# The attention mask as one row of the low-part keys, with a second copy of the queries and two query buffers in place of three

**Profile.** The page is one execution under the profiler, slowest core; times in us unless marked ns, Lnnn a source line. Parts: engine busy times, 40 slices in busy tenths (PEclk is TensorE's granted clock), DMA queues, the critical chain, the costliest instruction groups (busy, mean ns, idle before and its releaser), DMA issues.

```text
span 2082.4 us, 32589 instructions
## 1 busy us (share of the span) xinstructions
PE 1936.3 (93%) x10356; PEld 1478.9 (71%) x10356; DVE 1325.8 (64%) x3457; ACT 822.7 (40%) x2021; POOL 250.6 (12%) x181
## 2 busy tenths in 40 slices
PE   2687999999999999999999999989999999999985
PEld 2465777677777778777777777777787777776763
DVE  4674666576675676657766666756665676656553
ACT  1214444533344343434434433443435344355440
POOL 1003110111103010111102011020201111021000
PEclk9798999989998999989999999989999899999997
DMA  6550000000000000000000000000000000000000
GB/s 199 62 121 10 1 3 3 14 1 3 6 1 15 3 4 4 4 12 4 3 4 15 1 6 4 1 15 4 4 3 15 1 3 4 3 4 3 3 3 6
DMA packets 24329, 30.07 MB, mean 14 GB/s; under 512 B 2694, under 2 KB 19110, under 8 KB 24134
## 3 DMA queue, kind: packets, MB, share of 16 engines
q1 hardware_dynamic: 21616, 23.86, 5.2%
q10 hardware_dynamic: 1942, 2.11, 0.3%
q0 software_dynamic: 576, 1.71, 0.3%
HBM read 18.23 MB, written 9.44 MB: 13 GB/s over the span
## 4 chain that ended last, share of the span: by engine, by line
PE 84%; issue 5%; DVE 3%; DMA 1%; ACT 1%; POOL 0%; DVEq 0%; SPq 0%; POOLq 0%; ACTq 0%
PE attn_out L1283 12%; PE ring L1168 10%; PE scores L1262 8%; PE ring L1320 7%; PE probs_t L1271 7%; PE ring L1179 6%; PE ring L1303 6%; PE scores L1260 6%; PE ring L1337 4%; PE ring L1236 4%; PE scores L1263 4%; PE ring L1244 3%; PE ring L1291 2%; PE ring L1329 1%; DMA sb_x_tok<-in_x_dram 1%
## 5 line engine op out<-in xcount | busy, mean ns | idle before, releaser
L1074 ACT ACTIVATE sb_late<-sb_late,sb_minus_max 128x512 f32<-128x512 f32 (+3 forms) x512 | 286.0, 559 | 296.0 <-DVE sb_minus_max L1547 292.9
L1547 DVE CUSTOM_DVE_ANT_0 sb_late<-scores,sb_toeplitz,sb_null_s 128x512 f32<-128x512 f32 (+3 forms) x512 | 278.8, 548 | 194.0 <-PE scores L1263 93.1
L1283 PEld LDWEIGHTS attn_out<-sb_values,sb_late 128*128 128x128 f32 x2560 | 347.7, 195 | 63.2 <-issue 26.1
L1283 PE MATMUL attn_out<-sb_values,sb_late 128*128 128x64 f32 x2560 | 360.2, 272 | 11.9 <-ACT sb_late L1078 10.6
L1078 ACT ACTIVATE sb_late<-probs_t 128x512 f32<-128x512 f32 (+3 forms) x399 | 172.1, 431 | 353.0 <-PE probs_t L1271 348.9
L1271 PE MATMUL probs_t<-sb_ident,sb_late 128*128 128x128 f32 x1280 | 230.5, 278 | 1.9 <-ACT sb_late L1078 1.9
L1262 PE MATMUL scores<-sb_k_high,sb_qT 128*128 128x512 f32 (+3 forms) x512 | 215.7, 421 | 0.0
L1271 PEld LDWEIGHTS probs_t<-sb_ident,sb_late 128*128 128x128 f32 x1280 | 166.7, 159 | 16.9 <-issue 10.2
L1260 PE MATMUL scores<-sb_mask_row,sb_mask_one 64*128 64x512 bf16 (+3 forms) x512 | 158.2, 309 | 10.9 <-DVE sb_minus_max L1547 10.6
L1263 PE MATMUL scores<-sb_k_low,sb_qT 128*128 128x512 f32 (+3 forms) x512 | 167.7, 328 | 0.0
L1179 PE MATMUL ring<-sb_down_w,sb_hidT 128*128 128x256 f32 x640 | 152.7, 382 | 6.3 <-DVE sb_hidT L1444 4.1
(11 more groups left out here) (237 smaller groups left out, 3093.3 us busy)
## 6 DMA issues: line engine op xcount, KB each, us to landing
bias_rows<-sb_xnT SPq DMA_DIRECT2D x1, 5120.0 KB, 53.9
sb_x_tok<-in_x_dram SPq DMA_DIRECT2D x8, 512.0 KB, 3.6
sb_toeplitz<-bias_rows SPq DMA_DIRECT2D x16, 256.0 KB, 5.3
out_dram<-sb_late SPq DMA_DIRECT2D x32, 128.0 KB, 1.7
sb_down_w<-in_L_cond_w_down_dram POOLq DMA_DIRECT2D x1, 1024.0 KB, 8.2
sb_wq_w<-in_L_cond_Wq_dram ACTq DMA_DIRECT2D x1, 1024.0 KB
sb_wout_w<-in_L_cond_Wout_dram ACTq DMA_DIRECT2D x1, 1024.0 KB
sb_stage<-in_L_cond_w_gate_dram SPq DMA_DIRECT2D x2, 512.0 KB, 9.6
```

The lines of the kernel that those rows point to most:

```text
L1074: act.activation(prob[:, n % 3, 0:width], prob[:, n % 3, 0:width], ACT.Exp, scale=-1.0, bias=minus_max[:, n:n + 1], accum_out=row_sum[:, n ...
L1283: mm = pe.matmul(attn_out[:, at:at + DH], probT[:, n % 2, j * P:(j + 1) * P], values[:, j, :], start=(j == 0), stop=(j == t))
L1547: dve.tensor_tensor_reduce(prob[:, n % 3, 0:width], scores[n % 2][:, 0:width], toeplitz[:, h, SEQ - width:SEQ], -1.0, null_s[:, t % 2, 1, ...
```

**Timings so far.**

- median of 3 runs: 2088.43 us (2085.27 to 2088.68)
- span of the profiled execution: 2082.4 us
- TensorE matmuls, busy: 1936.3 us (93%)
- TensorE weight loads, busy: 1478.9 us (71%)
- VectorE, busy: 1325.8 us (64%)
- ScalarE, busy: 822.7 us (40%)
- mean granted TensorE clock: 0.953
- TensorE busy from 1000 to 1237 us: 231.71 of 237.00 us

**Reference program.**

```
q = l2norm((xn @ Wq) by heads) * q_scale        # 16 heads of 64
k = l2norm(xn @ Wk) * k_scale                   # one head of 64, and a null key
sim = 8 * (q @ k.T) + attn_bias
sim = where(causal, -max, sim); sim = where(mask, sim, -max)
attn = softmax(sim); out = attn @ v             # v too has a null row
out = ln(out @ Wout, g_out)
```

**Modification.** The rows of the low-part keys that met the upper (whole) half of the queries no longer hold keys: row 0 holds the mask, rows 1 to 63 are zero. It is multiplied by a second copy of the queries, `qM`, whose row 0 is one, rows 1 to 63 zero, and rows 64 to 127 the rounded queries. The mask product is gone. ScalarE writes each query group twice (128 and 64 partitions), and there are two buffers of each kind. The small product with the null values is given 128 rows with zeros in place of 16. Three tiles share memory with others to make room. The plans' costs of two kinds of steps and some orders are adapted.

```diff
-        ... "QTr": "A.9",
-        "S": f"T{.06 + .16 * w}",
+        ... "QTr": "A1.8",
+        "S": f"T{.36 + .03 * w}",
...
-    return i - 3 if i > 2 else 2 * TT - 2 + i
+    return i - 2 if i > 1 else 2 * TT - 2 + i
...
-        "QTr": [("QT", i)] + ([("S", GRP * buffer_before(i) + GRP - 1)] if i != 2 else []),
+        "QTr": [("QT", i), ("S", GRP * buffer_before(i) + GRP - 1)],
...
-        "WN": [("OE", 2 * i + 1)],
+        "WN": [("OE", 2 * i + 1)] + back("WO", i, 1, TT),
...
-        ffn0_w = sb("ffn0_w", [P, DC, D])
+        kv = sb("kv", [P, TT, KVN])
+        ffn0_w = kv[:, :, :].rearrange("p t n -> p (t n)")[:, 0:DC * D].rearrange("p (c n) -> p c n", c=DC)
...
-        null_w = sb("null_w", [H, D])
+        null_w = sb("null_w", [P, D])
...
-        qT = [sb(f"qT{i}", [P, GRP, P]) for i in range(3)]
+        qT = [sb(f"qT{i}", [P, GRP, P]) for i in range(2)]
+        qM = [sb(f"qM{i}", [P, GRP, P]) for i in range(2)]
...
-        null_nT = sb("null_nT", [H, P])
+        null_nT = sb("null_nT", [P, P])
...
-        xqT = sb("xqT", [P, DC, P])
+        xqT = hid[:, HID - DC * P:HID].rearrange("p (c t) -> p c t", c=DC)
...
-                if i > 2:
-                    act.wait_ge(s_filled, q * SLOTS + GRP * (i - 2))
-                elif i < 2 and not sec.first:
-                    act.wait_ge(s_filled, q * SLOTS - GRP * (1 - i))
-                act.activation(qT[i % 3][:, :, :].bitcast(F32R), w[:, :], ACT.Copy)\
+                if i > 1 or not sec.first:
+                    act.wait_ge(s_filled, q * SLOTS + GRP * (i - 1))
+                act.activation(qT[i % 2][:, :, :].bitcast(F32R), w[:, :], ACT.Copy)
+                act.activation(qM[i % 2][DH:P, :, :].bitcast(F32R), w[DH:P, :], ACT.Copy)\
                    .then_inc(ring_freed[sec.pair("QT", i)], 1)
...
-                queries = qT[n // GRP % 3][:, n % GRP, :].bitcast(F32R)
-                pe.matmul(s, mask_one[0:DH, :], mask_row[0:DH, 0:width], start=True, stop=False)
-
-                pe.matmul(s, queries, k_high[:, 0:width].bitcast(F32R), start=False, stop=False)
-                pe.matmul(s, queries, k_low[:, 0:width].bitcast(F32R), start=False, stop=True).then_inc(s_filled, 1)
+                both, high = qT[n // GRP % 2], qM[n // GRP % 2]
+                pe.matmul(s, both[:, n % GRP, :].bitcast(F32R), k_high[:, 0:width].bitcast(F32R), start=True, stop=False)
+                pe.matmul(s, high[:, n % GRP, :].bitcast(F32R), k_low[:, 0:width].bitcast(F32R), start=False, stop=True)\
+                  .then_inc(s_filled, 1)
...
-                dve.tensor_scalar(mask_row[0:1, :], mask_u8[0:1, :], -MASKED, MASKED, ALU.mult, ALU.add)\
+                dve.tensor_scalar(k_low[0:1, :].bitcast(F32R), mask_u8[0:1, :], -MASKED, MASKED, ALU.mult, ALU.add)\
...
-                dve.tensor_tensor(k_low[:, :].bitcast(F32R), k_whole, k_high[:, :], ALU.subtract)\
+                dve.tensor_tensor(k_low[DH:P, :].bitcast(F32R), k_whole[DH:P, :], k_high[DH:P, :], ALU.subtract)\
...
-            dve.memset(mask_row[:, :], 0.0).then_inc(main_set, 2)
-            dve.wait_ge(main_set, 2)
+            dve.memset(null_nT[:, :], 0.0).then_inc(main_set, 1)
+            dve.memset(k_low[:, :], 0.0).then_inc(main_set, 1)
+            for part in qM:
+                dve.memset(part[:, :, :], 0.0).then_inc(main_set, 1)
+            dve.wait_ge(main_set, 4)
+            for part in qM:
+                dve.memset(part[0:1, :, :], 1.0).then_inc(main_set, 1)
+            dve.wait_ge(main_set, 6)
```

More of the change, by code:

```diff
@@ L62 @@
 EXPONENT = 0x7F800000
-CLEARED, POOL_SET = 5, 5
+CLEARED, POOL_SET = 4, 5
 BACK = 1.0 - 2.0 ** -22
@@ L89, in parts @@
         "KVr": "A.53", "KN": "V1 G.96", "KX": "V.67", "KT": "T.43", "KTr": "A1.1 V.6",
[1 row of a table removed]
-        "S": f"T{.06 + .16 * w}", "M": f"V{.13 + .133 * w}", "X": f"A{.28 + .107 * w}", "T": f"T{.109 * w}",
[1 row of a table added]
+        "S": f"T{.36 + .03 * w}", "M": f"V{.13 + .133 * w}", "X": f"A{.28 + .107 * w}", "T": f"T{.109 * w}",
         "Tr": f"A{.05 + .107 * w}/V{.065 + .133 * w}", "PV": f"T{.214 * w - .05}",
@@ L187, in after @@
         "OE": [("NL", i), ("X", i * GRP + GRP - 1), ("PV", i * GRP + GRP - 1)] + back("OT", i // 2, 1, TT),
-        "OT": [("OE", 2 * i + 1)] + back("WO", i, 1, TT), "OTr": [("OT", i)], "WN": [("OE", 2 * i + 1)],
+        "OT": [("OE", 2 * i + 1)] + back("WO", i, 1, TT), "OTr": [("OT", i)], "WN": [("OE", 2 * i + 1)] + back("WO", i, 1, TT),
         "WNr": [("WN", i)], "WO": [("OTr", i), ("WNr", i)] + back("DN", i, 1, TT),
@@ L447, in adaln_ffn_kernel @@
         toeplitz = sb("toeplitz", [P, H, SEQ])
-        mask_one = sb("mask_one", [P, P], BF16)
         wout_w = sb("wout_w", [P, HP, D])
-        null_w = sb("null_w", [H, D])
+        null_w = sb("null_w", [P, D])
         gout = sb("gout", [P, D])
@@ L707, in _ @@
                     dve.memset(n_up[:, HK - 1, :], 0.0).then_inc(cleared, 1)
-                    link(dve.memset(mask_one[:, :], 0.0))
-                    dve.memset(mask_one[0:1, :], 1.0).then_inc(cleared, 1)
                     dve.memset(ones_row[:, :], 1.0).then_inc(cleared, 1)
                     link(dve.memset(null_v[:, :, :], 0.0))
+                    link(dve.memset(null_w[:, :], 0.0))
                     dve.memset(rows[:, SEQ:SEQ + P], NEG).then_inc(cleared, 1)
@@ L814, in _ @@
                     dve.wait_ge(pe_nullw, 1)
-                    link(dve.tensor_copy(null_w[:, :], attn_out[0:H, 0:D]))
+                    link(dve.tensor_copy(null_w[0:H, :], attn_out[0:H, 0:D]))
         x_high, x_low = sb("x_high", [P, DC, SEQ]), sb("x_low", [P, DC, SEQ])
@@ L834, in adaln_ffn_kernel @@
         rstd = sb("rstd", [P, TT])
-        kv = sb("kv", [P, TT, KVN])
         knorm = sb("knorm", [P, 3, TT])
@@ L839, in adaln_ffn_kernel @@
         k_high, k_low = sb("k_high", [P, SEQ]), sb("k_low", [P, SEQ])
-        mask_row = sb("mask_row", [P, SEQ], BF16)
         qn = sb("qn", [P, H, 2, DH])
@@ L1085, in null_transposed @@
                 w = filled(sec, "WN", t)
-                act.activation(null_nT[:, :], w[0:H, 0:P], ACT.Copy).then_inc(ring_freed[sec.pair("WN", t)], 1)
+                act.activation(null_nT[0:H, :], w[0:H, 0:P], ACT.Copy).then_inc(ring_freed[sec.pair("WN", t)], 1)
             def xq_transposed(sec, q, t):
@@ L1358, in _ @@
             pe.sem_inc(pv_done, 1)
-            pe.wait_ge(main_set, 2)
+            pe.wait_ge(main_set, 6)
             pe.wait_ge(ld_attn, 16 * 6)
```

**After the run.** The edit cost 1.1% of the run time.

The changed kernel took 2109.19 us (median of 4 runs, 2108.11 to 2113.30) beside 2088.55 us of the kernel before on the same chip: a ratio of 1.0108, 95% interval 1.0091 to 1.0125. It is slower by about 1%, where 1937 us was forecast.

The account below looks back on a forecast made before the run. The prediction took TensorE to bound the kernel where the change acts, holding 84% of the chain of waits. Its sum was 2088 - 174 - 7 + 30 = 1937 us, 8 times in 10 between 1890 and 2000 us.

Parts of the forecast that it names:

- What leaves TensorE's queue leaves the time: 174 us for the mask products: On TensorE, removing 512 mask products saves 0.34 us for each slot, 174 us, unless another engine takes over.
- The estimate per slot: On TensorE, each slot saves 0.34 us: 0.23 us mean for the mask product's step plus 0.11 us on the way in.
- the step to 64 rows: On TensorE before the mask product, going from 128 rows to 64 costs 0.11 us, expected to go too.
- 7 us for the null product on 128 rows: On TensorE, the null product loses two row-count changes for each of 32 tiles, saving some 7 us.
- ScalarE's time costs little: On ScalarE, 40% busy, 64 added copies of about 1.0 us each cost little time.
- 30 us back for two buffers, the longer copy, waits of VectorE and a lower clock: Across the kernel, buffer waits, longer copies, surfacing VectorE waits, starting fills and a somewhat lower clock take back 30 us.
- The lower clock: On TensorE, denser work brings a somewhat lower granted clock, counted within the 30 us taken back.
- The strongest way to the other side: Two buffers and the longer copy stall TensorE at all 64 query groups, over 3 us each: about 2100 us; slower 0.06.

**Why the prediction was wrong.**

**What slowed the kernel.** The main cause is the order of the work. The kernel's instruction order comes from a greedy planner with fixed targets ("paces"), one of them the share of the plan in which the next sequence's experts should be done. The rule for two query buffers enters that planner, the targets stayed as they were, and the plan that came out lets the old sequence's attention slots run out before the next sequence's first queries are made. With the mask product simply left out the kernel took 1976.1 us; with the planner's rule set for two buffers besides, but three buffers in memory, 2087.4; with two buffers in memory too, 2083.6. Conversely, with four of the target numbers of the looped plan changed, and every instruction, buffer and copy of the change kept, the kernel took 2007.5 us instead of 2109.2.

The sign of such an order is the time between the last old and the first new score: 41.5 us in the change, where it was 13.7. Where the time goes differs from order to order. In the change TensorE stands still for 14.8 of the 41.5 us, and waited 69.9 us in all for the normalised queries, where it had waited 9.5. In the kernel that has only the mask product left out and two buffers, that wait stays at 9.5 us. There TensorE stands still 66.2 us longer than without the two buffers, in large part for slots that wait for ScalarE and VectorE, and is busy 41.3 us longer with the same products at a lower mean clock, 0.938 where it was 0.952.

**What leaves TensorE's queue leaves the time: 174 us for the mask products.** The mechanism held and the size was too large. With the product alone left out, TensorE was busy 155.7 us less and the kernel 111.65 us faster; much of the rest came back as waits of the slots for ScalarE and VectorE (the two largest went from 10.6 us each to 27.9 and 23.2). The estimate per slot was not the main error: where nothing waits, the high product at 256 columns starts 0.37 us sooner, with 0.31 forecast for this width. The error was to count it in all 512 slots as time, when a slot's other engines were close behind TensorE. That the step to 64 rows has a price of its own showed: two transposes followed by the mask product took 0.32 us from start to start, followed by the high product of 128 rows 0.15. The Trainium skill ("TensorEngine Tiling (Array Packing)", Key Properties) says that a change of tiling mode drains TensorE; by that rule such a price is to be expected, and the two distances agree with it, though the next product's weights differ too.

**7 us for the null product on 128 rows.** Not separable. With the second copy taken out of the change again, the null product, the shared memory, the mask in the keys' row and the fills together left the time within 1.2 us of a kernel that had none of them.

**ScalarE's time costs little.** Not so in the order that was built. ScalarE was 40% busy, but with the old cost of a slot's scores in the plans the changed kernel took 2119.2 us, and 2084.8 us when the second copy was left out, in instructions and in the plans' cost: 34.4 us, or 0.54 us for each of 64 copies of 1.02 us. Since the longer cost also changes the order, it is not settled how much of this is the copy as it runs. It need not cost that much: with the other paces, and all copies there, the six middle sequences, which run in a loop, took 1356.2 us, beside 1355.0 us in the kernel that only drops the mask product and has no second copy.

**30 us back for two buffers, the longer copy, waits of VectorE and a lower clock.** This is the step that failed. What came back was 133 us in place of 30 (the sum below), and the order alone, with three buffers there, cost 2087.4 - 1976.1 = 111.3 us. It was not looked for: the forecast treated the order of the work as given, although the diff showed that it is computed from the very costs and rules that were changed. The lower clock was forecast from denser work, which no run shows. It came with thinner work: between two sequences of the change TensorE was busy 2.27 of 10 us and ran at the lower level behind that, so that a query product took 5.96 us instead of 3.70.

**The strongest way to the other side** was named as two buffers and the longer copy stalling TensorE at all 64 query groups, about 2100 us. The time is near the measured 2109.2, but by luck, for the mechanism did not show: the copies waited 1.6 us in all for the slots that used a buffer, and in the kernel without the mask product a third buffer under the same order bought nothing.

**The sum, as measured:** 2088 - 112 for the product + 108 for the order of two buffers + 1 for the other pieces + 34 for the second copy - 10 for the plans' new cost of a slot's scores = 2109 us. The forecast had 181 us of gain where 112 came, and 30 us of loss where 133 came. The terms are differences between kernels in this sequence; another sequence could share them out differently.

**What stays open.** With other paces a looped sequence takes 226.0 us, hardly longer than the 225.8 us of the kernel that only drops the mask product, yet the whole is 31.4 us longer than that kernel. Of this, 6.7 us lie ahead of the second sequence's first score and 22 to 23 us behind the last sequence's, outside the looped plan, whose paces alone were changed; the plans of the first and the last sequence were not tried with others. Neither the kernel before nor the one without the mask product was tried with other paces, so it is not shown how much of the 101.7 us only undoes the harm of the rule and how much any order might have gained. Which step of the planner lets the slots run out early under the two-buffer rule was not isolated either.

**What to carry to other kernels.**

Where a program computes the order of the instructions from costs and rules, a change to a cost, a buffer count or a rule changes the whole order, and targets that were tuned for the old order have to be tuned again before the change is judged: here that was worth 101.7 us of a change that looked 1% slower. Price a removed product twice, once by TensorE's distances and once by asking what the other engines of the same slot need in that time. And look first at the seams between outer iterations: a long dependent chain there is hidden only as long as old work is left to run beside it.

**What was not expected of the hardware.**

A ScalarE copy of 64 partitions took as long as one of 128: 1020 and 1022 ns for 1024 elements. Halving the partitions bought nothing.

VectorE's write of the mask row, one partition of 512 elements, took 403 to 416 ns in all eight sequences before, and 406 to 1896 ns after, with a median of 1694. In the stretch below, of the change, GpSimd multiplies the queries (line 970) until 1122.28 by its timeline:

```profile
1119.94 2.34 POOL L970 TENSOR_TENSOR sb_qn<-sb_qn 128x1024 f32<-128x1024 f32 x1 [2.61 <-ACT sb_qn L1051]
```

VectorE's write (line 1467) ends at 1122.56 by VectorE's timeline of the same stretch:

```profile
1120.89 1.67 DVE L1467 TENSOR_SCALAR sb_k_low<-sb_mask_u 1x512 fp32r<-1x512 uint8 x1 [2.03 <-issue]
```

At the seam before this one the write ends 0.27 us behind GpSimd in the same way. All five slow writes of the change start while this GpSimd instruction runs, and the three of 406 or 407 ns do not. The output's type changed from bf16 to fp32r as well, but that is not the cause: in the run with the mask product left out and two buffers, which still writes bf16, six writes took 407 to 415 ns and the two that start inside the GpSimd instruction 1945 and 2442 ns. The first of these:

```profile
390.85 2.34 POOL L972 TENSOR_TENSOR sb_qn<-sb_qn 128x1024 f32<-128x1024 f32 x1 [2.72 <-ACT sb_qn L1053]
...
391.52 1.95 DVE L1467 TENSOR_SCALAR sb_mask_row<-sb_mask_u 1x512 bf16<-1x512 uint8 x1
```

It ends at 393.47, 0.28 us behind GpSimd. The Trainium skill ("GPSIMD Engine Reference", Specifications) says that GpSimd shares its interfaces to SBUF with VectorE, and that they contend where a VectorE instruction runs in a 2-port perf mode or has two SBUF inputs. The traces agree that the two can get in each other's way; this write has one SBUF input, and no trace shows its mode. No score waited for it.
